# A transformer block with its loop written out as one row of slots

**Profile.** The page is one execution under the profiler, slowest core; times in us unless marked ns, Lnnn a source line. Parts: engine busy times, 40 slices in busy tenths (PEclk is TensorE's granted clock), DMA queues, the critical chain, the costliest instruction groups (busy, mean ns, idle before and its releaser), DMA issues. The chain is left out here.

```text
span 461.9 us, 9637 instructions
## 1 busy us (share of the span) xinstructions
PE 395.9 (86%) x2844; PEld 200.2 (43%) x2844; DVE 343.3 (74%) x1360; ACT 292.0 (63%) x606; POOL 206.9 (45%) x395
## 2 busy tenths in 40 slices
PE   2656786999899998999899989998999899989735
PEld 2332422344444554455445544545454445443323
DVE  5667585688898879887988888888888698851122
ACT  1240382677587768776787768785878486757311
POOL 6341243255455545455544644564555335425310
PEclk9985597999999999999999999999999999998985
DMA  3135345235532373327422662256325632100000
GB/s 120 40 103 182 131 139 202 99 104 179 197 116 99 123 243 139 102 94 240 180 92 92 205 221 99 92 180 227 103 82 170 220 106 80 56 3 25 23 1 23
DMA packets 48727, 56.95 MB, mean 123 GB/s; under 512 B 5688, under 2 KB 42552, under 8 KB 48696
## 3 DMA queue, kind: packets, MB, share of 16 engines
q1 hardware_dynamic: 48696, 56.58, 36.4%
HBM read 28.91 MB, written 25.69 MB: 118 GB/s over the span
## 5 line engine op out<-in xcount | busy, mean ns | idle before, releaser
L775 DVE CUSTOM_DVE_ANT_0 sq<-sq,causal 128x512 f32<-128x512 f32 (+3 forms) x512 | 241.2, 512 | 57.4 <-PE sq L444 55.2
L580 ACT ACTIVATE probs<-st 128x384 f32<-128x384 f32 (+1 forms) x384 | 197.3, 530 | 97.7 <-PE st L421 94.5
L421 PE MATMUL st<-q_stack,k_stack 99*128 99x512 bf16 (+3 forms) x512 | 136.8, 309 | 24.4 <-DMA q_stack<-shift_T 13.9
L444 PE MATMUL sq<-k_stack,q_stack 96*128 96x512 bf16 (+3 forms) x512 | 136.6, 311 | 9.7 <-DMA k_stack<-parts 3.7
L421 PEld LDWEIGHTS st<-q_stack,k_stack 99*128 99x128 bf16 x512 | 42.6, 98 | 127.4 <-ACT probs L580 81.1
L459 PE MATMUL po<-probs,v_ones 128*32 128x512 f32 (+3 forms) x1024 | 96.9, 453 | 0.9 <-POOL probs L939 0.9
L939 POOL TENSOR_SCALAR_AFFINE_SELECT probs<-probs 128x512 f32<-128x512 f32 x128 | 77.8, 635 | 44.3 <-PEq L546 44.3
L775 DVE DVE_READ_ACCUMULATOR2_ANT max_row<- 128x1 f32 x512 | 73.3, 143 | 0.0
L444 PEld LDWEIGHTS sq<-k_stack,q_stack 96*128 96x128 bf16 x512 | 45.6, 100 | 35.4 <-DVE max_row L775 14.5
L954 POOL TENSOR_TENSOR parts<-rest,parts 128x512 bf16<-128x512 f32 x32 | 37.0, 1157 | 39.7 <-ACT parts L675 39.7
L918 POOL TENSOR_SCALAR shift<-max_row 128x16 bf16<-128x16 f32 x32 | 8.3, 259 | 67.8 <-PEq L552 67.3
(11 more groups left out here) (90 smaller groups left out, 411.8 us busy)
## 6 DMA issues: line engine op xcount, KB each, us to landing
stacks_dram<-parts SPq DMA_DIRECT2D x30, 384.0 KB, 3.2
q_stack<-stacks_dram SPq DMA_DIRECT2D x30, 384.0 KB
k_stack<-stacks_dram SPq DMA_DIRECT2D x30, 384.0 KB
stacks_dram<-parts SPq DMA_DIRECT2D x30, 256.0 KB, 3.5
stacks_dram<-parts SPq DMA_DIRECT2D x30, 128.0 KB, 3.6
x_in<-in_x_dram SPq DMA_DIRECT2D x8, 256.0 KB, 2.8
x_res<-in_x_dram SPq DMA_DIRECT2D x8, 256.0 KB, 2.7
out_dram<-y SPq DMA_DIRECT2D x8, 256.0 KB, 2.7
```

What stands on the lines that cost most here:

```text
L421: last = nc.tensor.matmul(ps[:, at:at + N - kb * P], lhsT=k_stack[0:SHIFTED, pg, h, kb * P:(kb + 1) * P], rhs=q_stack[0:SHIFTED, pg, h, kb ...
L444: last = nc.tensor.matmul(ps[:, at:end], lhsT=q_stack[0:STACK, g, h, qb * P:(qb + 1) * P], rhs=k_stack[0:STACK, g, h, 0:(qb + 1) * P], sta ...
L580: nc.scalar.activation(probs[:, pg % 2, h, lo:hi], st_bank[slot % ST][:, 0:hi - lo], ACT.Exp, scale=SCALE).then_inc(exp_done, 1)
L775: last = nc.vector.tensor_tensor_reduce(out=row, in0=row, in1=causal[:, N - (qb + 1) * P:N], scale=1.0, scalar=LOWEST, op0=ALU.add, op1=AL ...
```

**Starting point.**

| | us |
|---|---|
| median of 3 runs | 468.14 (467.23 to 468.39) |
| span of the profiled execution | 461.9 |
| TensorE matmuls busy | 395.9 (86%) |
| VectorE busy | 343.3 (74%) |
| ScalarE busy | 292.0 (63%) |
| GpSimd busy | 206.9 (45%) |
| VectorE, all 32 x_norm instructions (L727) | 17.3 |

**Reference program.**

```python
mod = (silu(c) @ wmod).reshape(8, 6, 1, 128)       # sa, ca, ga, sb, cb, gb
ga, gb = sign(g) * max(abs(g), 0.25)               # both gates
h = layernorm(x) * (1 + ca) + sa
q, k, v = h @ Wq, h @ Wk, h @ Wv                   # 16 heads of 16
p = softmax(causal(q @ k.T / sqrt(8)))
x = x + ga * ((p @ v) @ Wo)
h = layernorm(x) * (1 + cb) + sb
hp = h shifted by one token
r = sigmoid((mu_r*h + (1-mu_r)*hp) @ W_r.T)
k = (mu_k*h + (1-mu_k)*hp) @ W_k.T
out = x + gb * r * (square(relu(k)) @ W_v.T)
```

**Change tried.** The hardware loop and the iterations go. One Python loop over slots `S` writes the program out for each engine; a table for each engine says at which slot, counted from a batch's first score tile, each unit stands. Units of TensorE are cut into pieces at slots of their own. Within a group the tiles come widest first (all four heads' 512 columns, then 384, then the rest) in place of head by head. The turns MT and OT take a place in the rings st and sq in place of a spare bank and the bank po. The ones rows of k_stack (three of them are used) come by one DMA in place of a memset of 32 rows. At the start the condition load and the k_stack copies are issued by ScalarE. `hT` has two buffers and the copy `hT_v` is gone.

```diff
-SPARE = {
-    "V1": (0, 1, -1), "HT": (0, 3, 1), "MT0": (0, 6, -1), "H2T": (0, 6, -2),
-    "KT": (1, 0, -2), "R": (1, 1, -2), "Q0": (1, 4, 1), "MT1": (1, 5, 0), "K0": (1, 11, 1),
-    "KV": (2, 0, -2), "V0": (2, 3, 0), "Q1": (2, 5, 1), "MT2": (2, 5, 0), "K1": (2, 11, 1),
-    "OB0": (3, 2, -1), "MT3": (3, 5, 0), "OB1": (3, 6, -1), "WO": (3, 8, -1),
-}
-TURN_SLOTS = (2, 2, 1, 1)
-PV_SLOT = 7
-COPY_SLOT = 11
+LAG = 24
+MT_AT = 18
+PV_AT = (36, 40, 44)
+COPY_AT = 45
+OT_AT = 47
+PE_AT = {
+    "HT": (-45,), "Q0": (-41, -39), "Q1": (-31, -29), "K0": (-21, -19), "K1": (-10, -9),
+    "V0": (10, 13), "V1": (34, 37), "OB0": (63,), "OB1": (89,), "WO": (93, 94, 97, 98),
+    "H2T": (110,), "KT": (117, 118), "R": (121, 122), "KV": (127, 129),
+}
...
+SP_AT = {
+    "x": -92, "save_Q0": -33, "save_Q1": -17, "save_K0": -13, "stack_0": -8, "save_K1": -3, "stack_1": 0,
+    "stack_2": 12, "stack_3": 24, "x_res": 54, "store": 134,
+}
+def tile_of(s):
+    return s % GH, s // GH
...
-            sp.dma_start(cond_wm[:, :], cond_mod).then_inc(s_cond, 16)
...
+            sp.wait_ge(s_ones_row, 1)
+            sp.dma_start(k_stack[STACK:SHIFTED, :, :, :].rearrange("p g h n -> p (g h) n"),
+                         ones_row[0:PARTS, :].unsqueeze(1).to_broadcast([PARTS, STEPS * GH, N])
+                         ).then_inc(s_ones_stack, 16)
+            load_x(1)
+            first_stack(sp, 0, 0, s_first_q)
+            first_stack(sp, 1, 0, s_first_q)
...
+            def shift_turn(gg):
+                n = st_seq["MT", gg]
+                pe.wait_ge(shift_ready, gg + 1)
+                if n >= ST:
+                    pe.wait_ge(st_read, n - ST + 1)
...
+                nc.tensor.transpose(st_bank[n % ST][0:PARTS * GH * TT, 0:P // 2].bitcast(BF16),
+                                    shift[:, gg % 2, :, :], ident_b[:, :]).then_inc(st_ready, 1)
+            def out_turn(gg):
+                n = sq_seq["OT", gg]
+                pe.wait_ge(out_t_ready, gg + 1)
+                pe.wait_ge(sq_read, n - SQ + 1)
...
+            for S in range(END + 1):
+                if 0 <= S - LAG < UNITS * B:
+                    p2_tile(S - LAG)
+                if group_due(MT_AT, S) is not None:
+                    shift_turn(group_due(MT_AT, S))
+                if S < UNITS * B:
+                    p1_tile(S)
+                if group_due(OT_AT, S) is not None:
+                    out_turn(group_due(OT_AT, S))
+                for off, kbs in zip(PV_AT, ((0,), (1,), (2, 3))):
+                    if group_due(off, S) is not None:
+                        pv_blocks(group_due(off, S), kbs)
+                for u, b, piece in due(PE_AT, S):
+                    spare_unit(u, b, piece)
...
+            act.dma_start(cond_wm[:, :], cond_mod).then_inc(s_cond, 16)
...
+            hi_part("Q1", 0)
+            first_stack(act, 0, 1, s_first_k)
+            hi_part("K1", 0)
+            first_stack(act, 1, 1, s_first_k)
...
+            nc.gpsimd.memset(ones_row[:, :], 1.0).then_inc(s_ones_row, 1)
...
-            own(nc.gpsimd.memset(k_stack[STACK:P, :, :, :], 1.0))
```

More of the change, by code:

```diff
@@ L97, in build, with due, group_due @@
     PROB = KB[TT]
+    def due(table, S):
+        for u, at in table.items():
+            for i, off in enumerate(at if isinstance(at, tuple) else (at,)):
+                b, r = divmod(S - off, UNITS)
+                if r == 0 and 0 <= b < B:
+                    yield u, b, i
+    def group_due(off, S):
+        gg, r = divmod(S - off, SLOTS)
+        return gg if r == 0 and 0 <= gg < GROUPS else None
+    st_seq, sq_seq = {}, {}
+    for S in range(END + 1):
+        if 0 <= S - LAG < UNITS * B:
+            st_seq["p2", S - LAG] = len(st_seq)
+        if group_due(MT_AT, S) is not None:
+            st_seq["MT", group_due(MT_AT, S)] = len(st_seq)
+        if S < UNITS * B:
+            sq_seq["p1", S] = len(sq_seq)
+        if group_due(OT_AT, S) is not None:
+            sq_seq["OT", group_due(OT_AT, S)] = len(sq_seq)
+    spare_seq = [(u, b) for S in range(END + 1) for u, b, i in due(PE_AT, S) if i == len(PE_AT[u]) - 1]
+    spare_no = {ub: i for i, ub in enumerate(spare_seq)}
     with ExitStack() as ctx:
@@ L264, in user_before @@
[L264 to L288, removed]
+        s_ones_row = sem("s_ones_row")
@@ new lines, in build, with at_start @@
+        s_ones_stack = sem("s_ones_stack")
+        s_first_q = [sem(f"s_first_q{g}") for g in range(2)]
+        s_first_k = [sem(f"s_first_k{g}") for g in range(2)]
+        WRITES = len(BLOCK_RUNS)
+        GATES = 4
+        START_BANK = {"HT": spare[0], "Q0": spare[1], "K0": sq_bank[0], "Q1": st_bank[0], "K1": sq_bank[1]}
+        cond_bank = st_bank[1]
+        gate_bank = (sq_bank[2], spare[0], po_bank, st_bank[1])
+        def at_start(u, b):
+            return b == 0 and u in START_BANK
@@ new lines, in bank_of, with first_stack @@
+        def bank_of(u, b):
+            return START_BANK[u] if at_start(u, b) else spare[spare_no[u, b] % 2]
+        def first_stack(eng, g, i, seen):
+            u, stack, which = (("Q0", q_stack, Q_PARTS), ("K0", k_stack, K_PARTS))[i]
+            for part, done in enumerate((hi_done[u], mid_done[u], lo_done[u])):
+                eng.wait_ge(done, 1)
+                for s in range(len(which)):
+                    if which[s] == part:
+                        eng.dma_start(stack[s * HD:(s + 1) * HD, g, :, :],
+                                      parts[g * HD * GH:(g + 1) * HD * GH, i, 0, part, :]).then_inc(seen[g], 16)
@@ L311, in stack_group, with load_x, save @@
[L311 to L316, removed]
+            def load_x(c):
+                if c > 0:
+                    sp.wait_ge(norm_done, c)
+                sp.dma_start(x_in[:, :, :], x[c].rearrange("(t p) c -> p t c", p=P)).then_inc(x_loaded, 16)
+            def save(u, b):
+                i, half = (0 if u[0] == "Q" else 1), int(u[1])
+                if b > 0:
+                    for g in (2 * half, 2 * half + 1):
+                        n = b - 1 if half == 0 else b
+                        if n:
+                            sp.wait_ge(stacked[g], 16 * 2 * n)
+                sp.wait_ge(lo_done[u], b + 1)
+                for lo, hi in BLOCK_RUNS:
+                    if i == 0:
+                        src = parts[:, i, half, Q_PARTS[lo]:Q_PARTS[hi - 1] + 1, :]
+                    else:
+                        part = K_PARTS[lo]
+                        src = parts[:, i, half, part:part + 1, :].to_broadcast([P, hi - lo, N])
+                    sp.dma_start(scratch[i, half, lo:hi].rearrange("s g d h n -> (g d h) s n"), src
+                                 ).then_inc(saved[u], 16)
@@ L317, in stack_group @@
+            def stack_group(b, g):
+                half = g // 2
+                if b == 0 and half == 0:
+                    return
+                for u in (f"Q{half}", f"K{half}"):
+                    sp.wait_ge(saved[u], 16 * WRITES * (b + half))
+                if b > 0:
+                    sp.wait_ge(st_ready, st_seq["p2", UNITS * (b - 1) + SLOTS * (g + 1) - 1] + 1)
                 for i, stack in enumerate((q_stack, k_stack)):
                     sp.dma_start(stack[0:STACK, g, :, :].rearrange("p h n -> p (h n)"),
-                                 scratch[i, g // 2, :, g % 2].rearrange("s d h n -> s d (h n)")
+                                 scratch[i, half, :, g % 2].rearrange("s d h n -> s d (h n)")
@@ new lines, in _ @@
+            for S in range(END + 1):
+                if group_due(MT_AT + 2, S) is not None:
+                    load_shifts(group_due(MT_AT + 2, S))
+                for what, b, _ in due(SP_AT, S):
+                    if what == "x" and b >= 2:
+                        load_x(b)
+                    elif what.startswith("save") and b >= 1:
+                        save(what[5:], b)
+                    elif what.startswith("stack"):
+                        stack_group(b, int(what[6]))
+                    elif what == "x_res":
+                        load_residual(b)
+                    elif what == "store":
+                        store(b)
@@ L385, in _, with p2_tile @@
             sp.wait_ge(stored, 16 * B)
[L386 to L387 removed]
         @block.tensor
         def _(pe):
[L393 to L398 removed]
+            def p2_tile(u):
+                b, pg, (h, j) = u // UNITS, u % UNITS // SLOTS, tile_of(u % SLOTS)
+                if u == 0:
+                    pe.wait_ge(s_ones_stack, 16)
+                if u % SLOTS == 0:
+                    pe.wait_ge(shift_loaded[pg], 48 * (b + 1))
+                n = st_seq["p2", u]
+                if n >= ST:
+                    pe.wait_ge(st_read, n - ST + 1)
+                for kb, at in P2_BLOCKS[j]:
+                    last = nc.tensor.matmul(st_bank[n % ST][:, at:at + N - kb * P],
+                                            lhsT=k_stack[0:SHIFTED, pg, h, kb * P:(kb + 1) * P],
```

(257 more changed lines are left out.)

871 lines of the change are left out of this document (264 added, 607 removed), and 3 rows, old and new, of the table ACT_AT.

**Outcome.** Change in run time: +1.7%.

The changed kernel took 478.43 us (median of 4 runs, 472.46 to 489.06) beside 467.7 us before. Two of its runs at a lower granted clock are left out of the ratio, which is 1.0172 with a 95% interval of 1.0106 to 1.0237: slower by 1.7%, where 453 us was forecast. The profiled execution took 472.46 us; its span is 470.7 us against 461.9.

What follows compares the result with a forecast made beforehand. The prediction took TensorE as the bound of the steady part (busy 239.9 of 250 us from 100 to 350 us). From 468.1 us it took 11 for the start and 4 for the steady part: 453 us, 8 in 10 between 440 and 466.

Steps and rivals of the forecast that it cites:

- the steady part: TensorE's named waits from 80 to 380 us, 14.2 us in sum, fall by a third to a half: minus 4 us.
- strongest rival: Steady part: the shift-row wait may come 28 times, 23 us more, for about 473 us; chance of slower 0.14.
- The way to the other side: Turns six slots ahead, narrow tiles there: shift wait 28 times instead of 7, about 473 us; chance of slower 0.14.
- The start: Before the steady part: shorter first normalization and k_stack copies issued by ScalarE, together minus 11 us.
- The first step: Start: without GpSimd's 6.92 us memset the first four x_norm instructions take about 1.3 us, not 8.20: minus 7 us.
- the second step: Start: k_stack copies issued by ScalarE no longer stand behind the q_stack copies in one queue: minus 4 us.
- the half for the first tile: Start: the first score tile, at 29.73 us, waits 3.74 us for k_stack copies; part of the minus 4 us.
- The half for the second group: Start: the second group waits 2.30 us more on the same issue queue; part of the minus 4 us.
- The tail: End of the kernel: its chain of dependent steps stays, counted as 0, perhaps minus 1 us.

**Why the prediction was wrong.**

The main cause: a group's shift rows are turned on TensorE, copied, and written by DMA, and the group's first key-side tile waits until they land. The new order of slots left only 4.6 to 5.2 us of TensorE's time between the turn and that tile, where it had been 5.5 to 8.5, and in two groups of four, as a rule the second and third, the rows land later than that. TensorE's wait for them from 80 to 380 us went from 7.8 to 20.0 us (22.0 with two waits that the profile puts down to VectorE). Seven batches took 20.1 us longer, all of it idle time of TensorE, and 12 to 14 of the 20.1 are this wait. With the turn alone set three slots earlier the kernel took 460.96 us, 0.9908 of the kernel before, where the change as made stands at 1.0172; with the shift rows left out it took 463.8 us, 0.9933.

Most of the lost work is not the narrow score tiles but the value matmuls: all 2.7 us of a group's value matmuls had stood behind the turn, and in the new order 0.8 to 0.9 us of them do. The score tiles lost 0.2 to 0.9 us, part of it because the turn had stood seven slots ahead of its use in three groups of four and now stands six ahead in all. In the second group the DMAs of the shift rows also stand behind three of a save in the issue queue, 2.6 us after their copy. These shares are read from the traces; no run separates them.

- The step that failed is the steady part, minus 4 us: it was plus 20.1. The forecast took TensorE's named waits (14.2 us) as something that finer pieces, and turns that no longer hold the bank po, would lessen by about a third. The pieces do help: with every unit in one piece the kernel took 492.69 us, 1.0569 of the kernel before. But a wait for a DMA depends on how much work lies between its start and its use, and for the shift rows the forecast did not add that up, though its own strongest rival turned on it.
- The way to the other side, with a chance of 0.14: the shift wait would come 28 times at 1.1 us in place of 7, 23 us more, for about 473. That the place of the turn would make the rows late was right. The rest was not. The forecast took the waits of the kernel before for those of the turn six slots ahead; six of the seven were in the third group, whose turn stood seven ahead and whose rows landed about 6 us after their last issue, behind two stack loads, and the group at six slots had one, of 0.26 us. In the changed kernel the wait came 13 times in 300 us and not 28, mostly in the second and third groups, and was up to 2.9 us long. The terms of that rival add up to 476, not 473. So that 23 us lies close to the 20.1 measured is in part luck.
- The start, minus 11 us: the first key-side tile came 5.3 us earlier, and not by the way forecast. The first step, minus 7 us for the memset of the ones rows, was right in its cause and was lost again. The first normalization took 1.11 us in place of 8.20 once GpSimd's memset of 6.92 us was gone. The Trainium skill, page "SBUF — State Buffer", section "SBUF: two separate sides", says that GpSimd and VectorE, the latter in a 2-port mode, share a port pair that one instruction holds to its end, so that the other is blocked. The two traces agree with that in time: the two normalization instructions issued beside the memset took 7.03 and 6.83 us and ended within 0.14 us of it, where one takes 0.34 us with GpSimd idle; in which mode they ran no run shows. But VectorE's first maximum started at 30.96 us, and before at 31.04. In VectorE's program the normalization of the second batch stands ahead of that maximum, and it waited until 29.90 for GpSimd; GpSimd stood at parts that ScalarE made only after issuing twelve k_stack DMAs. So of the second step, minus 4 us for issuing those DMAs from ScalarE, the half for the first tile was wrong in kind: the issues left one queue and held up ScalarE's own work. This is read from the trace, and no run moved the issues back. ScalarE's timeline after:

```profile
17.45 3.21 ACTq L263 DMA_DIRECT2D k_stack<-parts  x5
20.71 0.58 ACT L594 CAST parts<-sq 128x512 bf16<-128x512 f32 x1 [2.87 <-issue]
```

The half for the second group held: its wait of 2.30 us for the queue is gone, and the turn of the first group's shift rows came at 41.51 us in place of 44.01. The other 2.8 us came unforecast: those rows landed 4.65 us after their turn in place of 7.51; in the kernel before, two stack loads (41.58 and 42.55 us) had been issued just ahead of them.
- The tail, 0 to minus 1 us: the last batch and the tail together were 5.9 us shorter. No run takes that apart.
- How the wait binds: with the shift rows left out the kernel took 463.8 us, not the 446 to 455 us expected of that run, because the stack load of the next batch then ended waits of 1.3 to 3.0 us. So the two DMA legs were nearly equally short of work to cover them. That rings, tile order and pieces cost something too is seen in the 2.5 us of other waits in a batch against 0.8 before; what each of them costs was not tried.

**What to carry to other kernels.**

When a schedule is written in slots, count the microseconds of work between the start of each DMA leg and its use, group by group, and see what stands behind the start: here value matmuls that moved ahead of it took away 1.9 us in every group, more than the narrower tiles and a lost slot did. In one issue queue, look for large transfers that stand just ahead of the small one that the bound engine waits for: here that small one landed 4 to 6 us after its last issue, and 1.1 to 1.2 us in most other cases. The one exchange in the queue that was tried by itself, with a save, took one wait away and gained nothing in total. When a start is shortened, follow each engine's own program order down to the first instruction of the steady part; the gain ends at the first thing that another engine still holds.

**What the runs showed of the hardware that was not expected.**

Waits of 2 to 2.6 us in an otherwise full stretch could go along with a fall of TensorE's clock. The steady part of the kernel before ran at a granted clock of 1.00 from 100 to 350 us. In the changed kernel, right behind the wait of 2.60 us that ended at 107.99 us, the clock was at the lower of its two levels (1.2 GHz):

```profile
94.70:107.70 13.00, 10.33 (x78) 4.89 (x77) 10.34 (x45) 8.12 (x18) 7.04 (x17) 1.00 0.36 124
107.70:114.50 6.80, 6.51 (x21) 2.77 (x22) 2.27 (x6) 2.27 (x4) 1.62 (x4) 0.50 0.46 148
```

Other waits as long, 2.80 us at 228.46, were followed by none. With the save of Q1 two slots later, each of the five waits of 2.4 to 3.9 us in third groups came with such a stretch. With the shift rows left out, two neighbouring batches of the same work show the price:

```profile
142.31:195.48 53.17, 47.72 (x362) 27.38 (x360) 42.82 (x169) 35.66 (x75) 24.84 (x48) 0.94 0.40 135
195.48:244.18 48.70, 44.86 (x362) 26.18 (x360) 42.85 (x169) 35.67 (x75) 24.86 (x48) 1.00 0.45 148
```

The batch with a mean clock of 0.94 is 4.5 us longer, of which TensorE's idle time explains 1.6 (5.45 against 3.84); the other 2.9 are the same matmuls taking longer. So a wait can cost more than its length. On the page "TensorE: Matmul & The Clock Gate", section "HAM oscillation — how this bites in real kernels", the Trainium skill describes a kernel whose DMA waits throttle the clock again and again. The rows agree in kind: the stretch at the lower clock above lies right behind a DMA wait of 2.60 us.
